# Graph block: degrees in four column tiles, reciprocals through DRAM, unrolled orders with halves at both ends

**Profile.** The page is one execution under the profiler, slowest core; times in us unless marked ns, Lnnn a source line. Parts: engine busy times, 40 slices in busy tenths (PEclk is TensorE's granted clock), DMA queues, the critical chain, the costliest instruction groups (busy, mean ns, idle before and its releaser), DMA issues.

```text
span 167.3 us, 3221 instructions
## 1 busy us (share of the span) xinstructions
PE 147.0 (88%) x964; PEld 115.3 (69%) x964; DVE 138.6 (83%) x338; ACT 111.4 (67%) x212; POOL 116.4 (70%) x141
## 2 busy tenths in 40 slices
PE   0058797999999999999999999999999999997931
PEld 0056476787877787878788787877787878785610
DVE  0373879798999999898989898999999897978641
ACT  3072858595959687777869595959597777863520
POOL 2334759788787787878788788787887878747330
PEclk9999999999999999999999999999999999999996
DMA  4998080900929375664848291929384542020222
GB/s 114 351 350 281 18 298 6 291 25 16 298 68 269 107 209 173 155 221 81 299 77 293 73 297 46 272 78 277 103 238 138 175 148 63 0 63 0 67 63 63
DMA packets 26481, 25.77 MB, mean 154 GB/s; under 512 B 1120, under 2 KB 18272, under 8 KB 26464
## 3 DMA queue, kind: packets, MB, share of 16 engines
q1 hardware_dynamic: 25344, 25.17, 49.4%
q10 hardware_dynamic: 1120, 0.39, 0.9%
HBM read 21.37 MB, written 4.19 MB: 153 GB/s over the span
## 4 chain that ended last, share of the span: by engine, by line
PE 79%; issue 6%; POOL 5%; DVE 4%; DMA 2%; ACT 1%; POOLq 1%; DVEq 0%
PE agg_ps_l L251 17%; PE agg_ps_l L257 16%; PE v_ps_l L268 16%; PE v_ps_l L273 9%; PE deg_ps L308 5%; PE h_ps L323 4%; PE deg_ps L300 4%; PE h_ps L330 4%; PE h0T_ps L316 4%; DMA x_all<-in_x_dram 2%; DVE mask L494 1%; POOL rstd L608 1%; POOL nT_lo_l L627 1%; ACT expT_l L428 1%; POOLq L70 1%
## 5 line engine op out<-in xcount | busy, mean ns | idle before, releaser
L627 POOL TENSOR_TENSOR nT_lo_l<-nT_l,nT_hi_l 128x512 fp32r<-128x512 f32 x32 | 41.8, 1306 | 21.0 <-ACT nT_hi_l L420 12.3
L251 PE MATMUL agg_ps_l<-mask,h_hi 128*128 128x512 f32 x128 | 37.1, 412 | 0.1
L257 PE MATMUL agg_ps_l<-mask,h_lo 128*128 128x512 f32 x128 | 34.7, 393 | 0.0
L615 POOL TENSOR_TENSOR h_lo<-h,h_hi 128x512 fp32r<-128x512 f32 x16 | 24.8, 1548 | 13.6 <-ACT h_hi L405 13.6
L494 DVE TENSOR_SCALAR mask<-adj_in 128x1024 fp32r<-128x1024 int32 x32 | 27.3, 893 | 2.5 <-DMA adj_in<-in_adj_dram 2.3
L257 PEld LDWEIGHTS agg_ps_l<-mask,h_lo 128*128 128x128 f32 x128 | 23.9, 188 | 4.7 <-DVE h_lo L471 0.2
L251 PEld LDWEIGHTS agg_ps_l<-mask,h_hi 128*128 128x128 f32 x128 | 23.1, 192 | 4.8 <-issue 0.5
L398 ACT ACTIVATE h<-x_all,shift,rstd 128x128 f32<-128x128 f32 x64 | 26.2, 481 | 0.0
L420 ACT ACTIVATE nT_hi_l<-nT_l 128x512 fp32r<-128x512 f32 x32 | 20.1, 629 | 8.1 <-DVE nT_l L478 8.0
L621 POOL TENSOR_TENSOR h1T_lo<-h1T,h1T_hi 128x512 fp32r<-128x512 f32 x16 | 23.7, 1479 | 2.1 <-ACT h1T_hi L415 2.1
L428 ACT ACTIVATE expT_l<-v_ps_l,bias 128x512 f32<-128x512 f32 x32 | 21.8, 681 | 4.2 <-PE v_ps_l L273 3.5
(11 more groups left out here) (55 smaller groups left out, 259.3 us busy)
## 6 DMA issues: line engine op xcount, KB each, us to landing
adj_in<-in_adj_dram SPq DMA_DIRECT2D x16, 1024.0 KB, 6.1
x_all<-in_x_dram SPq DMA_DIRECT2D x16, 256.0 KB, 6.2
out_dram<-out_sb SPq DMA_DIRECT2D x16, 256.0 KB, 2.5
weights<-in_L_gnn_w_rel_dram ACTq DMA_DIRECT2D x2, 128.0 KB, 5.0
weights<-in_L_gnn_w_root_dram ACTq DMA_DIRECT2D x2, 64.0 KB, 5.9
bias_in<-in_L_gnn_b_dram ACTq DMA_DIRECT2D x2, 0.5 KB, 6.6
```

The source lines that it names most:

```text
L251: nc.tensor.matmul(agg_ps[layer][:], h_hi[:, k, :], mask[b.parity][:, k, :], start=(k == 0), stop=False)
L257: mm = nc.tensor.matmul(agg_ps[layer][:], h_lo[:, k, :], mask[b.parity][:, k, :], start=False, stop=(k == K - 1))
L615: nc.gpsimd.tensor_tensor(h0_lo[:], h0[:], h0_hi[:].bitcast(F32), ALU.subtract).then_inc(h0_lo_done, 1)
L627: nc.gpsimd.tensor_tensor(nT_lo[layer][:], nT[layer][:], nT_hi[layer][:].bitcast(F32), ALU.subtract).then_inc(n_lo_done[layer], 1)
```

**Old kernel.**

| | before |
|---|---|
| median of 3 runs | 169.5 us (169.04 to 170.25) |
| profiled execution | 169.11 us, span 167.3 us |
| busy PE / DVE / ACT / POOL over the span | 147.0 / 138.6 / 111.4 / 116.4 us |
| first TensorE work | 10.27 us (transposes of h0) |
| PE busy in 12 to 20 us, 20 to 28 us, 28 to 60 us | 6.16, 7.50, 31.60 us |
| PE busy in 150 to 156, 156 to 162, 162 to 167.3 us | 5.05, 4.32, 0.66 us |
| one step, from the h0 transposes at 81.09 us to those at 90.02 us | 8.93 us |
| start to start of neighbouring 512-column matmuls there | 0.23 us |
| min(exp(v) - 1, 0) on VectorE, 128x512, x32 | 660 ns each |
| copy of the reciprocal row on ScalarE, 128x512, x16 | 600 ns each |
| DMA | 25.77 MB, mean 154 GB/s; about 350 GB/s in the second and third fortieth of the span |

**Reference program.**

```python
# x (16, 512, 128) f32; adj (16, 512, 512) int32, symmetric, 0 or 1, diagonal 1
mask_punct = (adj == 1) & (adj != 1)      # relation 0, always empty
mask_aug = adj == 1                       # relation 1
deg = maximum(masks.sum(axis=2), 1.0)
def conv(x, w_rel, w_root, b):
    out = einsum('bnd,de->bne', x, w_root) + b
    for r in range(2):
        agg = einsum('bij,bid->bjd', masks[r], x) / deg[r]
        out = out + einsum('bjd,de->bje', agg, w_rel[r])
    return out
h = maximum(layernorm(x), 0.0)
h = elu(conv(h, w_rel1, w_root1, b1))
h = elu(conv(h, w_rel2, w_root2, b2))
out = x + h
```

**Patch.**

- Degrees (batches 2 to 15): a column of ones (32 wide) is the stationary operand and 128 columns of the mask move; the four blocks of columns go to four column tiles of TensorE, each of which writes 32 partitions of `deg_ps`. The 16 matmuls of a batch stay 16.
- Their clamped reciprocals (128x128) are saved to DRAM and read back as a row broadcast to 128 partitions, by two DMAs. The four TensorE transposes and the ScalarE copy stay for batches 0 and 1 alone.
- min(exp(v) - 1, 0) is made as -relu(1 - exp(v)) on ScalarE; h1 and h2 are held negated.
- Three adjacency buffers in halves, five masks, two of nearly every intermediate. All loads are issued by the sync queue, the weights behind batch 0.
- 28 transposes on TensorE before the data are there; batch 0 normalised in another way, by halves; the last batch's second layer by column halves, with its low parts on VectorE.
- Each engine has a written order of its own, differing at both ends from that of the middle steps.

```diff
             def sum_degrees(b):
+                pe.wait_ge(mask_done, 2 * (b + 1))
...
-                for j in range(K):
-                    for k in range(K):
-                        mm = nc.tensor.matmul(deg_ps[:, j:j + 1], halves[:, k, j * P:(j + 1) * P, 1], ones[:],
-                                              start=(k == 0), stop=(k == K - 1))
+                if b < PROMPT:      # PROMPT = 2
+                    ...
+                else:
+                    for k in range(K):
+                        for c in range(K):   # TILE = 32
+                            mm = nc.tensor.matmul(deg_ps[c * TILE:(c + 1) * TILE, 0:P], ones[:],
+                                                  halves[:, k, c * P:(c + 1) * P, 1], start=(k == 0), stop=(k == K - 1))
-            def spread_rdeg(b):
-                pe.wait_ge(rdeg_done, b.value + 1)
-                for j in range(K):
-                    mm = nc.tensor.transpose(deg_ps[:, j * P:(j + 1) * P],
-                                             rdeg[:, j:j + 1].to_broadcast([P, P]), ident[:])
...
+            def save_rdeg(b):
+                sp.wait_ge(rdeg_done, b + 1)
+                sp.dma_start(rdeg_all[b].rearrange("(c q) -> c q", q=P), rdegT[b % TWO][0:P:TILE, :]
+                             ).then_inc(rdeg_saved[b % TWO], 16)
+            def spread_rdeg(b):
+                sp.wait_ge(rdeg_saved[b % TWO], 16 * transfers(b, TWO))
+                wait(sp, n_done[1], b - MASKS + 1)
+                sp.dma_start(rdeg_row[b % MASKS][:], rdeg_all[b:b + 1, :].to_broadcast([P, N])
+                             ).then_inc(rdeg_row_loaded[b % MASKS], 16)
...
-                nc.vector.tensor_scalar(expT[layer][:], expT[layer][:], -1.0, 0.0, ALU.add, ALU.min
+                nc.scalar.activation(expT[layer][:, c], expT[layer][:, c], ACT.Relu, bias=1.0, scale=-1.0
...
+            def raise_clock():
+                pe.wait_ge(constants_set, 1)
+                for i in range(28):
+                    nc.tensor.transpose(deg_ps[:, i % K * P:(i % K + 1) * P], ident[:], ident[:])
...
+            def step(s):          # TensorE, steps 7 to 10
+                aggregate_hi(0, s, h0_hi, h0_hi_done)
+                sum_degrees(s + 1)
+                transpose_h0(s + 1)
+                aggregate_lo(0, s, h0_lo, h0_lo_done)
+                root_hi(1, s - 2, minus_h1T_hi, h1T_hi_done)
+                transpose_h1(s - 1)
+                transpose_h2(s - 3)
+                root_lo(1, s - 2, minus_h1T_lo, h1T_lo_done)
+                root_hi(0, s, h0T_hi, h0T_hi_done)
+                rel_hi(1, s - 2)
+                root_lo(0, s, h0T_lo, h0T_lo_done)
+                rel_lo(1, s - 2)
+                aggregate_hi(1, s - 1, minus_h1_hi, h1_hi_done)
+                rel_hi(0, s)
+                aggregate_lo(1, s - 1, minus_h1_lo, h1_lo_done)
+                rel_lo(0, s)
...
+            aggregate_hi(1, LAST, minus_h1_hi, h1_hi_done, 0)
+            aggregate_lo(1, LAST, minus_h1_lo, h1_lo_done, 0)
+            aggregate_hi(1, LAST, minus_h1_hi, h1_hi_done, 1)
+            aggregate_lo(1, LAST, minus_h1_lo, h1_lo_done, 1)
...
+            load_x(0)             # sync queue
+            load_adj(0, 0)
+            load_adj(0, 1)
+            load_x(1)
+            load_weights(0)
```

More of the change, by code:

```diff
@@ L72, in sb, with sbs @@
             return ctx.enter_context(nc.sbuf_tensor(name, shape, dt))
+        def sbs(name, count, shape, dt):
+            return [sb(f"{name}{i}", shape, dt) for i in range(count)]
         def psum(name, shape, dt):
@@ L119, in graph_block_kernel @@
[L119 to L122, removed]
+        block_stats = sbs("block_stats", TWO, [P, K, 6], F32)
+        mean_var = sbs("mean_var", TWO, [P, K, 2], F32)
+        var_eps = sbs("var_eps", TWO, [P, K], F32)
+        neg_mean = sbs("neg_mean", TWO, [P, K], F32)
+        rstd = sbs("rstd", TWO, [P, K], F32)
+        shift = sbs("shift", TWO, [P, K], F32)
@@ L172, in graph_block_kernel, with transfers @@
         h2_transposed = sem("h2_transposed")
-        rdeg_spread = sem("rdeg_spread")
-        def exists(batch):
-            return not isinstance(batch.value, int) or 0 <= batch.value < BATCHES
+        out_done = sem("out_done")
         def wait(eng, semaphore, count):
-            if not isinstance(count, int) or count > 0:
+            if count > 0:
                 eng.wait_ge(semaphore, count)
[L184 to L194, removed]
         def x_block(b, k):
-            return x_all[:, bass.ds(b.value * K + k, 1), :]
+            return x_all[:, b * K + k, :]
+        def transfers(b, buffers):
+            return len(range(b, PROMPT - 1, -buffers))
         block = ctx.enter_context(nc.Block())
@@ new lines, in _ @@
+            load_x(2)
+            load_adj(2, 0)
+            load_adj(2, 1)
+            load_weights(1)
+            load_x(3)
+            load_x(4)
+            load_x(5)
+            load_adj(3, 0)
+            load_x(6)
+            load_adj(3, 1)
+            save_rdeg(2)
+            load_adj(4, 0)
+            spread_rdeg(2)
+            load_x(7)
+            load_adj(4, 1)
+            save_rdeg(3)
+            load_adj(5, 0)
+            load_x(8)
+            spread_rdeg(3)
+            load_adj(6, 0)
@@ new lines, in _ @@
+            load_adj(5, 1)
+            save_rdeg(4)
+            load_x(9)
+            load_adj(7, 0)
+            spread_rdeg(4)
+            load_adj(6, 1)
+            save_rdeg(5)
+            load_adj(8, 0)
+            load_x(10)
+            spread_rdeg(5)
+            load_adj(7, 1)
+            store(0)
+            save_rdeg(6)
+            load_x(11)
+            load_adj(9, 0)
+            spread_rdeg(6)
+            load_x(12)
+            load_adj(8, 1)
+            save_rdeg(7)
@@ new lines, in _ @@
+            store(1)
+            load_adj(10, 0)
+            spread_rdeg(7)
+            store(2)
+            load_adj(9, 1)
+            store(3)
+            save_rdeg(8)
+            load_adj(11, 0)
+            spread_rdeg(8)
+            load_x(13)
+            load_adj(10, 1)
+            save_rdeg(9)
+            load_adj(12, 0)
+            load_x(14)
+            spread_rdeg(9)
+            load_adj(11, 1)
+            load_x(15)
+            save_rdeg(10)
+            store(4)
+            load_adj(13, 0)
@@ new lines, in _ @@
+            spread_rdeg(10)
+            load_adj(12, 1)
+            load_adj(14, 0)
+            save_rdeg(11)
+            store(5)
+            load_adj(13, 1)
+            spread_rdeg(11)
+            load_adj(15, 0)
+            store(6)
+            save_rdeg(12)
+            load_adj(14, 1)
+            spread_rdeg(12)
+            load_adj(15, 1)
+            save_rdeg(13)
+            store(7)
+            store(8)
+            spread_rdeg(13)
+            save_rdeg(14)
+            store(9)
@@ L236, in _ @@
+            store(10)
+            spread_rdeg(14)
+            save_rdeg(15)
+            spread_rdeg(15)
+            store(11)
+            store(12)
+            store(13)
+            store(14)
+            store(LAST, 0)
+            store(LAST, 1)
+            for i in range(TWO):
+                sp.wait_ge(out_stored[i], 16 * (BATCHES // TWO + (i == LAST % TWO)))
         @block.tensor
@@ new lines, in root_hi @@
+                bank = v_ps[0] if half == 1 else v_ps[layer]
+                if half == 1:
+                    pe.wait_ge(h_done[0], b + 1)
+                else:
+                    wait(pe, h_done[layer], b)
+                pe.wait_ge(hT_hi_done, b + 1)
+                c = columns(half)
+                for w in (weights_hi, weights_lo):
+                    nc.tensor.matmul(bank[:, c], w[:, layer, ROOT - REL, :], hT_hi[b % TWO][:, c],
+                                     start=(w is weights_hi), stop=False)
@@ new lines, in root_lo @@
+            def root_lo(layer, b, hT_lo, hT_lo_done, half=None):
+                bank = v_ps[0] if half == 1 else v_ps[layer]
+                if layer == 1 and b >= LATE_H1T:
+                    pe.wait_ge(h1T_lo_late, b - LATE_H1T + 1)
+                else:
+                    pe.wait_ge(hT_lo_done, b + 1)
+                c = columns(half)
+                nc.tensor.matmul(bank[:, c], weights_hi[:, layer, ROOT - REL, :], hT_lo[b % TWO][:, c],
+                                 start=False, stop=False)
@@ new lines, in _ @@
+            rel_lo(0, 6)
+            for s in range(7, 11):
+                step(s)
+            sum_degrees(12)
+            transpose_h0(12)
+            aggregate_hi(0, 11, h0_hi, h0_hi_done)
+            aggregate_lo(0, 11, h0_lo, h0_lo_done)
+            root_hi(1, 9, minus_h1T_hi, h1T_hi_done)
+            transpose_h1(10)
+            root_hi(0, 11, h0T_hi, h0T_hi_done)
+            root_lo(1, 9, minus_h1T_lo, h1T_lo_done)
+            sum_degrees(13)
+            transpose_h2(8)
+            rel_hi(1, 9)
@@ new lines, in _ @@
+            round_first_h0(0)
+            round_first_h0(1)
```

(300 more changed lines are left out.)

1012 lines of the change are left out of this document (664 added, 348 removed).

**Outcome.** Faster: a run takes 8.2% less time than it did.

The changed kernel takes 157.17 us (155.44 to 160.28, six runs) against 170.72 us for the kernel before (169.04 to 171.22, six runs): ratio 0.9178, 95% interval 0.9099 to 0.9256. Measured again, beside the experiments, it took 158.21 us against 169.65 us: ratio 0.9355, interval 0.9311 to 0.94. So 11 to 13.5 us were won; the forecast was 155.5 us, 150.5 to 161.5.

The account below looks back on a forecast made before the run. TensorE was taken to set the pace in the middle, with VectorE staying under it; 169.5 us less 6 for the middle, 5.5 for the start and 3 for the end gave 155, predicted as 155.5 us, 150.5 to 161.5.

Parts of the forecast that it names:

- the middle: Middle steps: TensorE's stream counts in full, and without the spread of the reciprocals the kernel loses 6 us.
- the start: Start: first aggregation earlier -3 us, TensorE already warmed -1, idle time mostly filled -1.5; 5.5 us in the sum.
- the end: End: halves and the low part on VectorE take off 2 us, the denser order before it another 1.
- the spread of the reciprocals: Middle: it holds TensorE for 0.41 us and goes for 14 batches, -5.7 us.
- the fewer bubbles: Middle: fewer bubbles from single buffers, -0.1 us more a step.
- the packed sum: Middle: 16 matmuls with 128 moving columns, 0.5 us a batch if column tiles run side by side, +1.3 us in all.
- about two small operations: Middle, VectorE: two clips of 0.66 us leave, these come; 8.5 us a step fall to some 7.4.
- should begin near 8.5 us: Start: first aggregation, at 11.65 us before, with batch 0's adjacency ahead of the weights and normalisation in halves: -3 us.
- The idle time that was to be filled: Start: the idle 1.8 + 0.5 us between 12 and 28 us mostly filled, -1.5 us.
- The warm-up: Start: TensorE already warmed when the first aggregation's four matmuls run (2.05 us, against 1.18 in the middle), -1 us.
- The denser order: End: the denser order before the last division and addition takes off another 1 us.
- strongest way to a slower kernel: Tiles one after another (+8 us), every division waiting behind large loads (+14 us): 172 us; slower by over 1%: 0.03.

**Why the prediction was right, and where its terms were wrong.**

The kernel became faster because each middle step of TensorE, the engine that sets the pace, shrank from 8.93 to 8.32 us; over some 13 steps that is 8 of the 11 us between the profiled spans (167.3 before, 156.7 and 156.2 us after). Of the 0.61 us a step, 0.39 is the new way of the degrees. The end gave about 2 us; what is left for the start is about 1. The forecast was 6 us for the middle, 5.5 for the start and 3 for the end, 14.5 in all. So the mechanism of the middle was right, but that the total fell well inside the range is in part luck: the middle gave 2 us more than forecast, the two ends some 5.5 less.

**The middle (forecast -6 us, measured about -8).** The forecast said that TensorE has no idle time there, so that the spread of the reciprocals over the partitions, 0.41 us a step, counts in full, and that the sum of degrees costs little more if the column tiles (32 columns of the array each) run side by side. That was right. What a step consists of, from start to start, in us:

| | before | changed, but degrees by TensorE transposes | changed | changed, but all sums in one tile |
|---|---|---|---|---|
| sum of degrees | 0.41 | 0.42 | 0.34 | 1.01 |
| spread | 0.41 | 0.44 | none | none |
| three other groups of transposes | 1.30 | 1.18 | 1.20 | 1.20 |
| 28 wide matmuls (the rest) | 6.81 | 6.67 | 6.78 | 6.78 |
| step | 8.93 | 8.71 | 8.32 | 8.99 |

With the old degree part put back into the changed kernel the step was 8.71 us, so the degree part is worth 0.39 us, 5.5 us over 14 batches. The kernel as a whole took 170.54 us with it; some 4.2 us of that are waits for the reciprocal in the last batches, which I put down to where the spreads stood in that kernel's order; no run moved them. The other 0.22 us is there without it: the new order, which second buffers allow, puts the narrow groups beside one another. I read that from the table and the timelines (before, a wide group followed a narrow one in three places, and the one behind the sum took 1.10 us where 0.93 is usual; then in two); no run of its own shows it. Two terms were mis-sized: the fewer bubbles were put at 0.1 us a step, and order and buffers gave 0.22; the packed sum was put at 0.5 us, and holds TensorE for 0.34 to 0.36, or some 0.45 with what the wide group ahead of it takes longer.

**The column tiles.** The forecast left open whether they run side by side and took 0.5 us for 16 matmuls. They do: 16 matmuls of 128 columns take 0.34 to 0.36 us in four tiles, 22 ns each, and 1.01 us in one tile, 63 ns each, with which the kernel took 167.58 us (two runs) instead of 158.21. My first idea, that neighbouring matmuls have to be in different tiles, was wrong: issued tile after tile they took 0.37 us. With one tile all 16 also write the same 32 partitions, so that these runs can't say which of the two costs the time. The Trainium skill, "TensorEngine Tiling (Array Packing)", Key Properties, says that tiles work independently of one another; these runs agree.

The same section of the Trainium skill also says that a change of tiling mode drains the engine: the trace agrees in so far as the wide group ahead of the packed sum takes 1.04 us where the one ahead of the unpacked sum takes 0.93 to 0.95, about 0.1 us given back in each step.

**VectorE (a wrong step that cost nothing here).** The forecast called the new clamp and reciprocal "about two small operations" and let VectorE fall from 8.5 to 7.4 us a step. It fell only to 8.24 (29.7 of 30 us busy, in a shorter step): a reciprocal of 128x128 takes 941 ns and its clamp 288, where 128x4 took 164 and 145, so that 0.92 us of the 1.32 us that the clips free was spent again. With the clip back on VectorE (as one operation, the +1 left out) the step was 9.69 us, TensorE was busy for 26.8 of 30 us and the kernel took 172.82 us, 14.6 more than the changed one and 2% more than the kernel before. So the move of the clip to ScalarE, which looks like a side change, is the condition of the whole: the new way of the degrees without it makes VectorE the limit. That TensorE's step of 8.32 us still ended just above VectorE's 8.24 was luck: the forecast had counted on almost 1 us of room.

**The start (forecast -5.5 us, measured about -1).** The step that failed is that the first aggregation "should begin near 8.5 us" instead of at 11.65, with the first adjacency loaded ahead of the weights. The data were early (the first half mask was done at 7.25 us, the first half of the rounded h0 at about 8.7), but TensorE's order puts the transposes of h0 (the normalised input) first, which waited for VectorE until 9.78 us, then the sum of degrees and the spread, which waited for the reciprocal; the aggregation came at 12.13 us. The idle time that was to be filled was filled in part only: without the dummy transposes, TensorE had nothing to do for 11.1 of the first 28 us, before for 12.6. And a lead of the start can be lost again: in a second profiled execution of the changed kernel TensorE was 1.25 us ahead of the first at 53 us and level with it at 62.6, because VectorE waited 1.35 us for a store that stood behind loads in the same queue and took 7.9 us to land instead of 2.5. The kernel with the last batch in one piece shows the same wait (1.15 us); the forecast had no term for it.

**The warm-up (forecast -1 us, measured nothing that can be told).** The 28 transposes ahead of the data occupy TensorE from 1.72 to 7.44 us; a pause of 2.3 us follows, and in the profiled execution the granted clock stood at 0.50, the level of 1.2 GHz, from 10.2 to 17 us. The h0 transposes behind the pause took 0.71 us, against 1.09 without the warm-up, but the first two aggregation matmuls took 1.20 us with it and without it: the pace that it was to give had gone again before they ran. Without it the kernel took 158.98 us, against 158.21 with it, and the intervals overlap.

**The end (forecast -3 us, measured about -2).** From the end of the last aggregation to the end of the span it took 9.5 us before and 7.3 to 7.8 after; with the last batch in one piece, and the low part (the rest of the rounding) on VectorE still, 9.5 again. So the halves gave all of it. Of the low part on VectorE nothing is left to see, though no run moved it alone: with the batch in one piece TensorE had six wide matmuls left to do before the exponential, and waited 1.44 us for VectorE's ELU of the batch before. The denser order ahead of it, put at 1 us, gave about 0.5: in the 12 us that end with the last aggregation TensorE was idle for 0.95 us in the kernel before and for 0.48 us in the changed one.

**The rivals.** The forecast's strongest way to a slower kernel was that the tiles run one after another and that every division waits for its row of reciprocals behind the large loads, together 172 us (its own terms make about 176). The rows landed after 5.0 us, in a step of 8.3, and no division waited for one; what came late behind loads was the store named above. Tiles one after another would have cost what the forecast said (1.01 us for the 16), but only with all sums in one tile.

**What to carry to other kernels.**

Where TensorE sets the pace, count what each narrow group holds it for, from start to start and with what the next wide group takes longer, and put narrow groups side by side (this last by the table above, not by a run of its own). When a result is laid out in another shape to spare one engine, price the elementwise work on the new shape on the engine that comes second: here a reciprocal grew from 0.16 to 0.94 us and would have taken the whole gain, had the clip not left. An operand that is ready early wins nothing while the engine's own order has other waits ahead of it.

**What the runs showed of the hardware that I had not expected.**

- Four column tiles overlap in both orders of issue that were run: 0.36 us round the tiles, 0.37 us tile after tile, 1.01 us in one tile, for 16 bf16 matmuls of 128 columns with 32 stationary columns.
- The reciprocal of VectorE costs by its width: 941 ns for 128x128 elements against 164 ns for 128x4, by these two over 6 ns a column, where a clamp of 128x128 took 288 ns.
- Matmuls went at half their pace while the recorded granted clock was 1.00: without the warm-up, four aggregation matmuls at 14.25 us took 2.05 us, and 1.18 us from 17.5 us on. The kernel before shows the same, 2.05 us at 11.65 us. With the warm-up the same stretch is recorded at 0.50 in part. So here the record of the clock alone didn't show the slow stretch; the pace of the matmuls did. The Trainium skill, "TensorE: Matmul & The Clock Gate", What's actually happening, gives the idle state as the slow one, which fits the pace of these first matmuls and not the 1.00 of the record.
